# 1/std of layer 1's output norm moved from the weights to the eviction, and parts of two k blocks loaded during the last einsum

**Profile.** The page is one execution under the profiler, slowest core; times in us unless marked ns, Lnnn a source line. Parts: engine busy times, 40 slices in busy tenths (PEclk is TensorE's granted clock), DMA queues, the critical chain, the costliest instruction groups (busy, mean ns, idle before and its releaser), DMA issues.

```text
span 1057.4 us, 40552 instructions
## 1 busy us (share of the span) xinstructions
PE 959.8 (91%) x16588; PEld 753.6 (71%) x16588; DVE 764.8 (72%) x1276; ACT 676.3 (64%) x1104; POOL 476.6 (45%) x416
## 2 busy tenths in 40 slices
PE   5679999599999999996999998699999999869997
PEld 5633444498899888995899997587878878745554
DVE  6836778866877868777999998764656646458886
ACT  5748777355666656555677775385766848547775
POOL 0002556674390843904787785291854909400000
PEclk9979999689999999998999998699999999989999
DMA  9900000001203112079999870004114050289995
GB/s 340 371 11 1 2 2 2 2 3 47 117 4 122 41 58 105 4 203 224 230 217 206 200 161 1 2 4 130 35 47 118 4 160 4 75 198 280 361 322 200
DMA packets 159903, 122.03 MB, mean 115 GB/s; under 512 B 70788, under 2 KB 136708, under 8 KB 157704
## 3 DMA queue, kind: packets, MB, share of 16 engines
q1 hardware_dynamic: 159752, 119.74, 39.8%
HBM read 69.38 MB, written 50.33 MB: 113 GB/s over the span
## 4 chain that ended last, share of the span: by engine, by line
PE 80%; DVE 7%; DMA 4%; issue 3%; ACT 3%; POOL 2%; SPq 1%; DVEq 0%; POOLq 0%; ACTq 0%
PE PS L508 69%; DMA AB<-x 3%; PE PS L803 3%; PE PS L818 3%; PE PS L850 2%; PE PS L595 2%; POOL AB L362 1%; PE PS L522 1%; DMA AB<-k_scratch 1%; DVE XT_ALL L1498 1%; SPq L376 1%; ACT WK L948 1%; DVE AB L1329 1%; DVE WK L1366 0%; DVE WK L1374 0%
## 5 line engine op out<-in xcount | busy, mean ns | idle before, releaser
L508 PE MATMUL PS<-EFF,XT_ALL 64*128 64x64 f16 (+1 forms) x11088 | 327.0, 199 | 8.8 <-POOL XT_ALL L1079 3.2
L508 PEld LDWEIGHTS PS<-EFF,XT_ALL 64*128 64x128 f16 (+1 forms) x11088 | 297.5, 97 | 51.4 <-issue 26.3
L508 PE MATMUL PS<-AB 64*128 64x128 bf16 (+2 forms) x2058 | 237.7, 284 | 22.3 <-POOL AB L1143 7.7
L508 PEld LDWEIGHTS PS<-AB 64*128 64x128 bf16 (+2 forms) x2058 | 198.7, 122 | 61.4 <-DVE XT_ALL L1331 14.2
L948 ACT ACTIVATE WK<-PS,T 128x512 f32<-128x512 f32 x256 | 174.5, 685 | 96.4 <-PE PS L508 84.8
L1143 POOL TENSOR_TENSOR AB<-WK,AB 128x512 f32 x128 | 145.3, 1163 | 111.4 <-ACT AB L958 110.5
L362 POOL TENSOR_TENSOR AB<-WK,MS 128x512 f32 x96 | 130.6, 1392 | 106.1 <-DVE WK L1366 106.0
L1079 POOL TENSOR_TENSOR XT_ALL<-AB,XT_ALL 128x512 f16<-128x512 f32 x60 | 71.0, 1187 | 140.8 <-DVE XT_ALL L1331 136.0
L1374 DVE TENSOR_TENSOR WK<-PS,WK 128x512 f32<-128x512 f32 x128 | 85.8, 686 | 32.2 <-ACT WK L948 32.2
L1366 DVE TENSOR_TENSOR WK<-PS,WK 128x512 f32<-128x512 f32 x128 | 86.7, 688 | 30.7 <-ACT WK L948 25.1
L1390 DVE BATCH_NORM_STATS2 REC<-WK 128x512 f32 x64 | 44.4, 694 | 58.7 <-ACT WK L977 58.7
(11 more groups left out here) (200 smaller groups left out, 1467.3 us busy)
## 6 DMA issues: line engine op xcount, KB each, us to landing
AB<-x SPq DMA_DIRECT2D x64, 512.0 KB, 7.0
p_scratch<-WK SPq DMA_DIRECT2D x32, 512.0 KB, 2.6
k_scratch<-WK SPq DMA_DIRECT2D x128, 128.0 KB, 1.9
AB<-k_scratch SPq DMA_DIRECT2D x32, 512.0 KB, 11.5
out<-AB SPq DMA_DIRECT2D x16, 1024.0 KB, 8.1
AB<-p_scratch SPq DMA_DIRECT2D x29, 512.0 KB, 8.0
AB<-p_scratch SPq DMA_DIRECT2D x2, 640.0 KB, 5.8
AB<-spread SPq DMA_DIRECT2D x1, 896.0 KB
```

The costliest lines, as they stand in the source:

```text
L508: return nc.tensor.matmul(dst, lhsT, rhs, start=start, stop=stop)
```

**Starting point.**

| what | value |
|---|---|
| median of 3 runs | 1055.02 us (1051.19 to 1056.0) |
| the profiled execution's own time | 1059.29 us |
| its span | 1057.4 us |
| TensorE busy (matmul) | 959.8 us, 91% |
| VectorE, ScalarE, GpSimd busy | 72%, 64%, 45% |
| chain that ended last, by engine | PE 80%, DVE 7%, DMA 4%, issue 3%, ACT 3%, POOL 2% |
| output stage, from one pair to the next | 3.26 us, TensorE 24.00 of 24 us busy at granted clock 1.00 |
| last einsum, from one channel to the next | 1.36 us |
| a one-column step of VectorE, to the next step | 0.19 us |
| two 128x128 by one-column float32 matmuls | 0.58 us |
| an eviction in the output stage, plain copy from PSUM | 0.54 us |
| a 128x512 eviction from PSUM with a scale per partition | 0.69 us |

**Computes.**

```python
def _sparse_norm(x, alpha, beta):
    m = jnp.mean(x)                  # over all of x
    v = jnp.var(x)
    nv = (x - m) * jax.lax.rsqrt(v + EPS)
    return alpha * nv + beta

zn = _sparse_norm(z, alpha_in, beta_in)        # z = _gn(x), a group norm
a = sigmoid(_lin(zn, W_ga, b_ga)) * _lin(zn, W_la, b_la)
b = sigmoid(_lin(zn, W_gb, b_gb)) * _lin(zn, W_lb, b_lb)
k = jnp.einsum('bitc,bjtc->bijc', a, b)
kn = _sparse_norm(k, alpha_o, beta_o)
out = x + sigmoid(_lin(zn, W_go, b_go)) * _lin(kn, W_lo, b_lo)
```

**Patch.** The output weights are now RAW times alpha, made during the preparation of layer 1. The sum of each output's weights is made there too, by one more matmul. After the statistics VectorE forms std/2, scales the residual's factor and the bias by it, and puts its reciprocal in column 6; the combination works on std/2 times the result, and the eviction multiplies by column 6. TensorE computes the gates of pair 1 ahead of the norm's two small matmuls and no longer waits for the weights; ScalarE takes the sigmoids of pair 1 before the square root. Of k's blocks 0 and 2 the first 48 channels are loaded during the last einsum, after the stores of its tenth channel are issued; the other 16 channels follow when all of k is stored.

```diff
+        EARLY_K = (0, 2)
...
-                    with sp.Fori(0, NQ) as q:
+                    with sp.Fori(0, NQ - 1) as q:
                         for c in range(CHUNK):
                             store_k(q, c)
-                    def load_k(b):
+                    def load_k(b, channels=slice(0, CH)):
                         s = b % PS1
                         for q in range(2):
-                            sp.dma_start(kt[q * CH:(q + 1) * CH, s, :].rearrange("c (r p) -> c r p", p=P),
-                                         k_dram[:, q, b * PR1:(b + 1) * PR1, :]
+                            sp.dma_start(kt[q * CH + channels.start:q * CH + channels.stop, s, :]
+                                         .rearrange("c (r p) -> c r p", p=P),
+                                         k_dram[channels, q, b * PR1:(b + 1) * PR1, :]
                                          ).then_inc(kt_in[s], 16)
+                    early = CH - CHUNK
+                    for c in range(CHUNK):
+                        store_k(NQ - 1, c)
+                        if c == CHUNK // 2 + 1:
+                            for s in range(4):
+                                sp.wait_ge(k_stored[s], 32 * (early // 4))
+                            sp.wait_ge(ein_done, CH + early + CHUNK // 2)
+                            for b in EARLY_K:
+                                load_k(b, slice(0, early))
                     for s in range(4):
                         sp.wait_ge(k_stored[s], 32 * (CH // 4))
                     sp.wait_ge(ein_done, 2 * CH)
                     for b in range(PS1):
-                        load_k(b)
+                        load_k(b, slice(early, CH) if b in EARLY_K else slice(0, CH))
...
# TensorE
-                           (PS[:, 6, 0:1], RAW[:, W_G:W_Z], shift_all[:, 0:1], False, True)])
+                           (PS[:, 6, 0:1], RAW[:, W_G:W_Z], shift_all[:, 0:1], False, True),
+                           (PS[:, 6, 4:5], RAW[:, W_Z:W_N], ones[:, 0:1])])
...
+                    pe.wait_ge(gate1_ready, 2)
+                    pair_gates(1)
                     small([(PS[:, 7, 0:1], ones, T[:, 0:1])])
                     small([(PS[:, 7, 2:3], ones, T[:, 3:4])])
-                    small([(PS[:, 7, 4:5], RAW[:, W_Z:W_N], T[:, 8:9])])
-                    pe.wait_ge(weights_ready, 2)
...
-                                pe.wait_ge(kt_in[b % PS1], 32 * (b // PS1 + 1))
+                                pe.wait_ge(kt_in[b % PS1], 32 * (b // PS1 + 1 + (b % PS1 in EARLY_K)))
...
-                        if j + 1 < NG // 2:
+                        if 1 < j + 1 < NG // 2:
                             pe.wait_ge(gate1_ready, 2 * j + 2)
                             pair_gates(j + 1)
...
# ScalarE
-                                             ACT.Copy).then_inc(ob_ready, 1)
+                                             ACT.Identity, scale=T[:, 6:7]).then_inc(ob_ready, 1)
...
-                    gate1_pairs(0, (0,), False)
+                    gate1_pairs(0, (0, 1), False)
                     root(NT + 5, T[:, 5:6], T[:, 4:5])
                     load_table(ACT.Sigmoid)
-                    gate1_pairs(0, (1,), False)
+                    act.wait_ge(weights_ready, 2)
...
# VectorE, after the statistics
-                    step(rsqrt(col(6), col(4), col(5), NT + 5, col(7)))
-                    step(V.tensor_tensor(col(6), col(6), VEC[:, V_AO:V_AO + 1], ALU.mult))
-                    step(V.tensor_tensor(col(7), col(6), col(2), ALU.mult))
-                    V.tensor_tensor(col(8), VEC[:, V_BO:V_BO + 1], col(7), ALU.subtract).then_inc(small_in, 1)
-                    step(V.tensor_scalar(EFF[:, E_Z:E_N], RAW[:, W_Z:W_N], col(6), None, ALU.mult))
-                    answer()
-                    final(V.tensor_tensor(col(34), PS[:, 7, 4:5], col(33), ALU.add), weights_ready, 2)
+                    step(V.tensor_tensor(col(7), col(35), col(2), ALU.mult))
+                    dve.wait_ge(std_ready, NT + 5)
+                    step(V.reciprocal(col(6), col(5)))
+                    step(V.scalar_tensor_tensor(col(5), col(4), col(6), col(5), ALU.mult, ALU.add))
+                    step(V.scalar_tensor_tensor(col(34), col(5), col(33), col(7), ALU.mult, ALU.subtract))
+                    step(V.tensor_scalar(col(5), col(5), 0.5, None, ALU.mult))
+                    step(V.tensor_tensor(col(24), col(24), col(5), ALU.mult))
+                    final(V.reciprocal(col(6), col(5)), weights_ready, 2)
...
# VectorE, preparation of layer 1
+                    step(V.tensor_copy(col(35), PS[:, 6, 4:5]))
...
# after biases_ready
+                    step(V.scalar_tensor_tensor(col(33), col(35), VEC[:, V_BO:V_BO + 1], col(33), ALU.mult, ALU.add))
+                    step(V.tensor_scalar(col(33), col(33), 0.5, None, ALU.mult))
+                    step(V.tensor_tensor(col(35), col(35), VEC[:, V_AO:V_AO + 1], ALU.mult))
+                    step(V.tensor_scalar(EFF[:, E_Z:E_N], RAW[:, W_Z:W_N], VEC[:, V_AO:V_AO + 1], None, ALU.mult))
```

**Forecast.** TensorE was taken to bound the kernel almost everywhere, the change acting in one gap: output stage 1 to 1.5 us earlier, against 0.3 + 0.2 us and 0.1 us in each of two evictions, giving 1054.0 us, range 1050.5 to 1057.0.

**Outcome.** New time over old: 1.0051, so slower.

| | before | after |
|---|---|---|
| median of 8 runs | 1054.79 us | 1061.31 us |
| range | 1051.19 to 1058.15 us | 1056.36 to 1066.52 us |
| after to before | | 1.0051, 95% interval 1.0033 to 1.0070 |
| the profiled execution's own time | 1059.29 us | 1059.43 us |
| its span | 1057.4 us | 1057.5 us |

The changed kernel is slower by 5.4 us (0.0051 x 1054.8; 3.5 to 7.4 by the interval). Already at the start of layer 1's preparation the profiled execution of after is 3.4 us ahead, in code that is the same. So the traces are compared piece by piece, each from a mark of its own. Channels are those of the last chunk, counted from 0.

The account below looks back on a forecast made before the run.

Parts of the forecast that it names:

- The first product hangs on k's first block and not on the norm chain: Output stage's start: set by the 6.80 us landing of k's first block; the norm chain is done 3.1 us earlier.
- Only 256 KB of block 0 remain, 3.4 us less: Last load of k's block 0: 2 x 128 KB instead of 2 x 512 KB, 1.1 us instead of 4.6.
- Loads and stores are 12.6 us of DMA work from 927, so all stores have landed by about 940 and 2 to 3 us are given back: End of the last einsum: 6.9 us loads plus 5.7 us stores; last store at about 940, not 937.28, losing 2 to 3.
- The wait for channel 10 costs up to 4 us: Channel 14 waits for channel 10's store; last evictions, statistics and norm chain move up to 4 us later.
- Channel 10's store queues behind the loads: DMA during the last einsum: the early loads, 1.57 MB, are issued ahead of six channels' stores, so channel 10's store waits.
- The strongest case against it, 1057 us: Output stage's start: stores queue wholly behind the loads, norm chain ends at 946, stage starts 1.5 us later, giving 1057 us.
- The output stage stays at 3.26 us a pair: Output stage: its pace stays at 3.26 us a pair, which TensorE fills.
- The preparation costs 0.5 us: Layer 1's preparation: one more product and copy ahead of its biases cost 0.3 + 0.2 us.
- The scaled eviction costs 0.1 us each at the end: Output stage's end: each of the last two evictions takes 0.1 us more.
- The sum: Whole kernel: stage start 1 to 1.5 us earlier, less the added preparation and eviction costs, gives about 1 us less.

**Why the prediction was wrong.**

The prediction was 1054.0 us, within 1050.5 to 1057.0, about 1 us less than before; the changed kernel took 1061.31 us beside 1054.79, slower by 5.4 us.

**The main cause.** The early loads of k fill the DMA engines while the last channels of k have yet to be stored, and ScalarE, which has four buffers, can't evict channel 14 until channel 10's store has landed (the last chunk's 16 channels are counted from 0). That wait is 7.64 us. It moves the stores of the last two channels, the statistics and the norm, and the first output product comes 16.55 us after channel 13's eviction instead of 13.72. With the early loads taken out of the changed kernel it comes at 13.26 us, and the kernel takes 1.0013 of the time before instead of 1.0051; with the early loads put alone into the kernel before, it comes at 17.12 us, and the kernel takes 1.0042. With half the bytes (one block) the wait is 3.11 us and the first output product comes at 12.07 us.

**Step by step:**

- *The first product hangs on k's first block and not on the norm chain.* Right for the kernel before, and for the changed one too: the block lands last in both.
- *Only 256 KB of block 0 remain, 3.4 us less.* Right: the load took 3.47 us instead of 6.80.
- *Loads and stores are 12.6 us of DMA work from 927, so all stores have landed by about 940 and 2 to 3 us are given back.* This is the step that failed. It let the engines work through a list that was all there from the start. From the issue of the first early load to the last landing it took 16.16 us (923.36 to 939.52). Channels 14 and 15 weren't in their buffers: their stores could be issued only after a wait for channel 10's. From channel 13's eviction to the last landing it is 6.01 us before (931.27 to 937.28) and 12.51 after (927.01 to 939.52), 6.5 us more where 2 to 3 were allowed. I had named the wait, but charged it to the norm chain alone and not to the stores behind it.
- *The wait for channel 10 costs up to 4 us.* Mis-sized: channel 14 came 6.97 us late. I had taken 229 GB/s for the loads and 277 for the stores, each from a stretch without the other; mixed in one queue the engines were full at 202 GB/s until channel 10's store had landed.
- *Channel 10's store queues behind the loads.* It does, but the delay does not need it. With the loads on a queue of their own, a store with no load ahead of it in its queue still took 9.44 us, channel 13 came 5.21 us late and channel 14 4.72.
- *The strongest case against it, 1057 us.* It had the right cause, stores held back by the loads, and the right direction, but half the size (a start 1.5 us later, measured 2.83) and the wrong last link: it let the norm chain set the start. In the changed kernel TensorE waited for the rest of k's first block, which is loaded only when the last store has landed.
- *The output stage stays at 3.26 us a pair.* Right, from the third pair on. That the gates of pair 1 were moved ahead was not priced at all. They had been TensorE's work between the first and the second product. Without them it idled for 1.59 us there, and the granted clock, 0.50 after the wait for k, stayed there through the second product (1.98 us instead of 1.09). From the first product to the third it took 8.56 us instead of 7.17; with the gates back in place, and no early loads, 7.37. By the Trainium skill, "TensorE: Matmul & The Clock Gate", section "HAM oscillation — how this bites in real kernels", waits for data put the clock back, and the work behind them starts cold; the first product of every kernel here agrees, at 1.98 or 1.99 us.
- *The preparation costs 0.5 us.* About right: the added matmul, copy and four steps delayed the first product of gates and values by 1.54 us, of which 0.67 was left at the first einsum.
- *The scaled eviction costs 0.1 us each at the end.* It is 0.69 us instead of 0.60 on the chain, and the stage's pace is untouched.
- *The sum.* Its terms do not give 1 us less: 3.4 less 2 to 3 is 0.4 to 1.4 earlier, not 1 to 1.5, and with 0.5 and 0.2 against it the kernel comes out between 0.7 us faster and 0.3 slower.

The pieces, 2.83 + 1.39 + 0.67 = 4.9 us, lie within the timed 3.5 to 7.4. With neither the early loads nor the moved gates the rest of the change shows no effect: 0.9996 (0.9977 to 1.0015). What the moved gates cost is read from the traces; the timed runs with and without them overlap.

**Left open.** Why loads and stores mixed in one queue move 202 GB/s, on two queues 247, and how the engines share their time between the queues, was not tried by itself. With one early block the distances in the trace give +0.7 us and the timed runs +3.8 (2.2 to 5.5); layer 0's late start in that trace, some 3 us, would account for it, but whether the timed runs have it was not settled. The profiled execution of the changed kernel also has 1.60 us less than the one before in the last einsum, where the granted clock happened to stay at 1.00; it is left out of the pieces.

**What to carry to other kernels.**

A transfer brought forward into a stretch that stores its own results isn't free when the engines have 0.3 to spare: ask which store a buffer is waiting for, and follow that wait through to the last store, not only to the next engine. When work is moved ahead out of a start-up, look at what fills the gap it leaves; behind a long wait, TensorE's clock is still low, and an idle gap there costs more than its length. A sum of bytes over bandwidth is a lower bound only when all of them are ready to go.

**What the hardware showed that was not expected.**

- Early loads and stores in one queue kept the DMA engines full (1.01) at 202 GB/s from 923.4 to 935.3; stores alone had moved 194 at 0.70, and loads alone 229 at 1.02. Within it, 925.4 to 934.0 showed 179 GB/s, and the 2 us after that, as the stores behind the loads landed, 340.
- A second queue raised this to 247 GB/s, but channel 9's store still took 9.44 us. In that kernel's page the early loads' queue has few, large packets (6 KB each; 1.57 MB in 256) where the sync engine's queue has 118.16 MB in 159560 (0.7 KB each over the whole kernel; 0.5 KB from 923 to 935, 1.40 MB in 2905):

```profile
q1 hardware_dynamic: 159560, 118.16, 39.7%
...
q10 hardware_dynamic: 256, 1.57, 0.6%
```

If the engines take turns by packets, that would favour the loads; no run here separates it.
- An idle stretch of 2.9 us on TensorE ahead of the last einsum was followed by 2.6 us at a granted clock of 0.50 in the kernel before, and by none in the changed one, with the same code there. It is worth 1.6 us in a trace.
